# Eight unused products of 512 columns around the second batch's routing

## The diff under test

Four products of 512 columns are issued behind `route(1)` and four behind `rank(1)`, each after the signal by which VectorE goes on. They write bank 0, and nothing reads them.

```diff
@@ route(g)
                     last = mm(bank[:, t * 16:t * 16 + 8], tile(split_lo, t), a_rboth[:, 0:8], start=False, stop=True)
                 last.then_inc(s_lgp, 1)
+                if g == 1:
+                    fill(ROW_BANK[2], 4)
 
```

## The computation

```python
# _L1_ffn_ref, cut: h = rmsnorm(x); q, k, v with rope; 4 heads, 2 kv heads
scores = jnp.einsum('bhtd,bhsd->bhts', q, k) / jnp.sqrt(jnp.float32(HD))
att = jax.nn.softmax(jnp.where(causal, scores, -1e30), axis=-1)
x = x + (att @ v) @ wo.T
flat = _rmsnorm(x, ln2_w).reshape(-1, Cx)
probs = jax.nn.softmax(flat @ router_w.T, axis=-1)
tp, ti = jax.lax.top_k(probs, TOPK)
weights = ...                      # the two best, normalised, per expert
for e in range(NE):
    hh = jax.nn.silu(flat @ w1[e].T) * (flat @ w3[e].T)
    out = out + weights[:, e:e + 1] * (hh @ w2[e].T)
```

## Baseline

| what | value |
|---|---|
| median of three runs | 760.08 us |
| profiled execution: its time, its span | 759.58 us, 757.6 us |
| mean granted TensorE clock over the span | 0.952 |
| TensorE (matmul) busy | 629.5 us, 83% |
| VectorE, ScalarE, GpSimd busy | 505.1, 376.5, 333.2 us |
| share of the chain that ended last: TensorE, GpSimd, VectorE, issue | 50%, 17%, 13%, 11% |
| `route(1)` on TensorE | 436.86 to 437.91 us |
| `rank(1)` on TensorE | 445.04 to 447.35 us |

### One profiled run, no edit

One profiled execution on the slowest core, in us unless ns is written; L12 is line 12 of the kernel. 1 busy time (PEld: TensorE's weight loads), 2 busy tenths in 40 slices (PEclk: granted clock), 3 DMA queues, 4 the chain that ended last, 5 costly groups with the idle time before them and its releaser, 6 DMA issues.

```text
span 757.6 us, 12803 instructions
## 1 busy us (share of the span) xinstructions
PE 629.5 (83%) x3534; PEld 484.8 (64%) x3534; DVE 505.1 (67%) x2017; ACT 376.5 (50%) x834; POOL 333.2 (44%) x391
## 2 busy tenths in 40 slices
PE   8793777777777769899889898899969799898997
PEld 7583655555555558686455356789847577676775
DVE  5926899999999996597488665645362635734454
ACT  4403676777677761454735635544311446203564
POOL 2204999999999981172360522544411000210000
PEclk9997899999999999999999969999989889997999
DMA  8964900000000000000230325222090000000011
GB/s 323 367 263 187 310 0 0 0 0 0 0 0 0 0 1 1 14 1 0 75 113 0 92 64 188 87 76 60 30 389 11 7 11 29 18 0 8 22 31 44
DMA packets 25716, 53.49 MB, mean 71 GB/s; under 512 B 5050, under 2 KB 22028, under 8 KB 25036
## 3 DMA queue, kind: packets, MB, share of 16 engines
q1 hardware_dynamic: 24044, 49.62, 18.7%
q0 software_dynamic: 1632, 3.37, 1.3%
HBM read 40.99 MB, written 19.96 MB: 80 GB/s over the span
## 4 chain that ended last, share of the span: by engine, by line
PE 50%; POOL 17%; DVE 13%; issue 11%; DMA 4%; ACT 3%; POOLq 0%; SPq 0%; DVEq 0%; ACTq 0%
POOL rss L1530 13%; POOL work L1525 4%; PE bank L1123 4%; PE bank L1117 4%; PE bank L834 4%; PE bank L701 4%; PE bank L697 3%; PE bank L1020 3%; PE bank L698 3%; DMA work<-in_adj_t 2%; PE bank L931 2%; PE bank L970 2%; PE bank L759 2%; PE bank L760 2%; PE bank L761 2%
## 5 line engine op out<-in xcount | busy, mean ns | idle before, releaser
L732 PE MATMUL bank<-ident,work 128*128 128x128 f32 x330 | 63.6, 298 | 67.3 <-ACT work L1200 64.7
L1525 POOL TENSOR_TENSOR work<-work 128x384 f32<-128x384 f32 x120 | 111.9, 933 | 5.9 <-ACT work L1196 1.9
L726 PE MATMUL bank<-f_m,work 128*128 128x128 f32 x660 | 103.1, 291 | 0.0
L1530 POOL TENSOR_TENSOR rss<-mv,power 128x3 f32<-128x3 f32 x120 | 98.9, 824 | 1.1 <-DVE mv L2304 1.1
L2292 DVE SCALAR_TENSOR_TENSOR work<-bank,rss,f_b 128x128 f32<-128x128 f32 x330 | 94.5, 340 | 5.4 <-POOL rss L1530 4.5
L732 PEld LDWEIGHTS bank<-ident,work 128*128 128x128 f32 x330 | 34.7, 143 | 90.1 <-ACT work L1200 77.7
L1196 ACT ACTIVATE work<-work 128x384 f32<-128x384 f32 x120 | 59.5, 496 | 64.9 <-DVE work L2292 58.2
L726 PEld LDWEIGHTS bank<-f_m,work 128*128 128x128 f32 x660 | 84.1, 194 | 11.5 <-ACT work L1204 8.3
L1423 ACT ACTIVATE work<-bank,pcol 128x512 f32<-128x512 f32 (+1 forms) x84 | 59.6, 725 | 31.6 <-PE bank L761 24.0
L2299 DVE BATCH_NORM_STATS2 stats<-work 128x6 f32<-128x128 f32 x330 | 74.6, 280 | 0.0
L1773 DVE SCALAR_TENSOR_TENSOR x<-bank,wcol,x 128x128 f32<-128x128 f32 x154 | 43.6, 345 | 34.3 <-PE bank L1123 34.2
(11 more groups left out here) (346 smaller groups left out, 1389.3 us busy)
## 6 DMA issues: line engine op xcount, KB each, us to landing
adj_lo_store<-adj_lo SPq DMA_DIRECT2D x1, 7744.0 KB, 21.8
slots_store<-in_slots SPq DMA_DIRECT2D x1, 7735.0 KB, 28.0
work<-in_adj_t SPq DMA_DIRECT2D x10, 704.0 KB, 9.8
adj_lo<-adj_lo_store SPq DMA_DIRECT2D x2, 2816.0 KB, 15.7
w_both<-in_moe_w SPq DMA_DIRECT2D x16, 171.0 KB, 2.4
work<-in_moe_w SPq DMA_DIRECT2D x16, 171.0 KB, 2.4
adj_lo<-adj_lo_store SPq DMA_DIRECT2D x3, 704.0 KB, 5.7
work<-slots_store SPq DMA_DIRECT2D x29, 65.0 KB, 1.9
```

The source lines that it names most:

```text
L726: last = mm(tile(PS[NF + g], n), tile(R[2], t), f0_m[:], start=True, stop=True)
L732: last = nc.tensor.transpose(tile(PS[g], n), tile(R[0], t), ident[:])
L1525: nc.gpsimd.tensor_tensor(R[0][:, c], R[0][:, c], R[1][:, c], ALU.add).then_inc(s_h1, 1)
L1530: nc.gpsimd.tensor_tensor(rss[:, c], mv[:, c, 1], power[:, c], ALU.pow).then_inc(s_hr, 1)
```

## Forecast, written ahead of the run

The prediction took TensorE, at half clock in the last attention group, to bound the kernel where the change acts. It put 5.2 us gained against 1.9 paid, 3.3 net: 756.8 us, range 754.6 to 760.2.

## Measured

Run time stayed within half a per cent, down by 0.47%.

The changed kernel took 758.05 us, the median of 20 runs (753.17 to 762.45), against 760.08 us before. The ratio to the kernel before is 0.9953, with a 95% interval of 0.9933 to 0.9974: about 3.6 us (0.0047 x 760.08) faster. This is not the ratio of the two medians, which stand only 2.03 us apart (0.9973, at the edge of that interval). The runs of both kernels scatter by several microseconds, because TensorE's clock falls in other stages too, and not in every run at the same moments: of the 20 runs after the change the fastest had a mean granted clock of 0.963, the slowest one of 0.947. The profiled execution of the changed kernel took 760.51 us, more than the 759.58 us of the profiled one before, while the stage of the change became shorter. So the stages are compared first, and the total by the ratio.

What follows compares the result with a forecast made beforehand.

Steps and rivals of the forecast that it cites:

- The main cause: Last attention group: TensorE at half clock until near 453.4 us; 512-column streams at two places should hold it at 1.00.
- The cost: Behind route and ranks: four products took 0.93 us at full clock, 1.86 us for both, all on the pace-setting engine.
- The gain: From 440 to 453.4 us: values 2.7 us less, keys 1.2, ranks and totals 1.3; 5.2 us in all.
- Nearly all of it at the end: Last copies and first expert blocks hang on the keys' and values' end, so nearly all 3.3 us net reaches the total.
- What the second group does: Behind the ranks: four 512-column products were expected to help hold the clock at 1.00; no separate gain given.
- The rival of the prediction: Same stage: four products too few, clock falls as before, costing 0.93 plus about 1.86 us, 762.9 us; slower given 0.11.

## Looking back

### Why the prediction was right, and where it was not

**The main cause was named.** The kernel before lost time because TensorE's clock was at its lower level, 1.2 GHz, from about 440 to 453 us, while TensorE was what everything waited for. The added products of 512 columns keep it at 2.4 GHz: the granted clock of 440 to 450 us went from 0.50 to 1.00, and the stage from the second batch's route to the last values from 23.24 to 19.17 us. That it is the wide products that do this, and not the time they take, was shown by putting eight products of 16 columns in their place at both points: the first eight took 0.89 us against about 1.0, the clock fell as before, the stage took 25.98 us, and the kernel was 0.7% slower than before the change. Nor is it the wait of 0.36 us for ScalarE that the first group fills: the narrow products filled it too. Chance is unlikely: in all five profiled executions with wide products behind the route the clock held there, in all three without them it fell, with stages that began anywhere from 436.41 to 440.88 us. The Trainium skill, in "TensorE: Matmul & The Clock Gate" (section "What's actually happening"), says that the lower clock is the default and that recent activity releases the higher one; the traces agree in direction (1.00 with the wide products, 0.50 without). They add that no long idle stretch is needed for a fall: in the kernel with wide products behind the route and narrow ones behind the ranks, the profile has TensorE busy for 5.89 of the 6 us from 444 to 450 us, and the clock fell in the last two of them.

**The cost was put too high.** The prediction charged the eight products in full, 1.86 us, to the engine that sets the pace. They lasted 1.02 us (in the chain) and 1.01 us (448.28 to 449.29), 2.03 in all, but the stage paid only 1.27. From the route's first product to the keys behind it TensorE took 2.78 us before (436.86 to 439.64) and 3.04 with the first four products in between (440.18 to 443.22): 0.26 us more. These four stand in part where TensorE had waited 0.36 us for ScalarE's exponential; what else made room for them was not taken apart. The second four cost their full 1.01 us.

**The gain was sized nearly right.** The prediction summed values, keys and ranks at both clocks to 5.2 us. From the same keys to those at which the clock is back in the kernel before, it is 14.14 us before (439.64 to 453.78) and, without the second four products, 8.80 after (443.22 to 453.03, less 1.01): 5.34 less. The sum took four pairs of keys where the trace has six; the two left out, less some longer waits for ScalarE, make the small rest. So 5.34 less 1.27, 4.07 us net, stood at the end of the values, and not 3.3.

**"Nearly all of it at the end" held only in part.** The prediction took it that what follows, the last copies and the first expert blocks, hangs on the end of keys and values alone. The first block also needs the second batch's rows, which GpSimd sends to their slots with eight instructions behind the ranks, and those got less ahead than the keys did. The last send began 2.24 us sooner after the stage's start (18.62 us, 20.86 before), against 4.07 for the end of the values. Its rows took 3.46 us to land, 2.3 before: the load of the experts' down weights (1536 KB), which SyncE issues at the end of the values, now came 0.31 us before the end of that send and not 1.53 us behind it. With the change the chain that ended last runs over these sends, the first block waits 0.32 us for its slot, and of 4.07 us 3.53 are left at the first block's first product. 3.53 of 760.08 us is 0.46%, which fits the ratio (0.9953, interval 0.9933 to 0.9974). So the forecast of 3.3 us came near in part by luck: 0.8 us too little in the stage and 0.5 us too much behind it nearly cancel, and the total, whose interval spans 2.0 to 5.1 us, could not have told 3.3 from 3.5.

**What the second group does was misread.** The prediction had the products behind the ranks hold the clock. With the products behind the route alone the clock stayed at 1.00 to the end of the values, and the stage took 18.36 us, 0.81 less than with both groups; yet the kernel took as long as before (ratio 1.0004). The values then ended 1.24 us before GpSimd's last send did, SyncE issued the down weights at once, and the last rows landed 7.53 us after their issue instead of 3.46; TensorE waited 3.83 us, and the clock fell behind that wait. Loading the weights behind the first slot loads, with no products behind the ranks, brought the landing to 2.3 us, made the wait vanish and gave a ratio of 0.9952. So in the change the second group buys time: it moves the end of the values, and with it the weights, 0.8 us back, from 1.14 to 0.31 us before the end of the last send. That narrow products do not serve there was seen when eight of 16 columns took their place: the clock fell behind them, and the ratio was 0.9991. The products behind the ranks alone gave nothing (ratio 1.0000): the clock had fallen already. The Trainium skill, in "DMA: Bandwidth & Descriptors" (section "Issuing engines are not separate DMA queues"), says that DMAs of different issuers run on the same 16 DMA engines and interleave; the trace agrees that they share them, but for the last send, with the products behind the route alone, it shows no interleaving: from 456.2 to 460 us 83 packets of the weights moved and none of the send's 32.

**The rival of the prediction** was that four products are too few and the clock falls all the same, at 762.9 us. With four products of 512 columns behind both places it did not fall in this stage; with eight of 16 columns it did (765.77 us, beside 760.86 for the kernel before).

**What stays open.** Remainders of a few tenths of a microsecond are not settled, since the totals scatter by several microseconds with clock falls in stages that nobody changed. How much of the ratio of 0.9952 with the weights loaded later comes from the load's new place itself was not tried without the products, nor was the later load with both groups. That narrow products behind the ranks let the clock fall rests on one profiled execution and on a ratio.

### What to carry to other kernels

Where a busy TensorE is at half clock in the middle of a kernel, look at what stands just ahead of the fall; a microsecond of wide, unused products behind a group of narrow ones can be cheaper than the fall (two such groups cost this stage 1.3 us and gave it back 5.3), while about the same time in narrow products bought nothing. Then look at what the earlier end sets free: here it was a large load that got in front of a small transfer on which the next stage waited, and, with the products behind the route alone, took the whole gain of the faster stage. One part of a change may work for another reason than the one it was put in for; measure each part alone before you drop one.

### What the runs showed of the hardware

The clock fell from 2.4 to 1.2 GHz while the profile shows TensorE busy: for 9.63 of 10 us from 430 to 440 us, just ahead of the fall, in the kernel with products behind the ranks alone, and for 5.89 of 6 us up to the end of the window of the fall with narrow products there. A small transfer of GpSimd's queue, 32 packets, moved nothing from 456.2 to 460 us beside a large one of SyncE's queue. It landed 7.53 us after its issue when the large one was issued 1.14 us before its instruction ended, after 3.46 us when it was 0.31 us before (the changed kernel), and after 2.3 us when it was 1.53 us behind (the kernel before).
